# Cross-attention and product-key experts: one of four row sums moves from ScalarE to a VectorE multiply with accumulator

## The diff under test

Of the four down rows of a half head, VectorE multiplies rows 1 to 3 in one instruction as before, and row 0 in a second one that also sums the products over the 512 values into the first column of `hid`. ScalarE sums rows 1 to 3 only. The last half head of all, which is done row by row, is as it was.

```diff
             def products(t, par, j):
 
-                down = four(t * HALVES + j)[:, :, 0:D]
-                return dve.tensor_tensor(
-                    down, down, xn_ps[:, par, :].unsqueeze(1).to_broadcast([P, HALF, D]), ALU.mult)
+                down = four(t * HALVES + j)[:, 1:HALF, 0:D]
+                dve.tensor_tensor(
+                    down, down, xn_ps[:, par, :].unsqueeze(1).to_broadcast([P, HALF - 1, D]), ALU.mult)
+                first = four(t * HALVES + j)[:, 0, 0:D]
+                return dve.tensor_tensor_reduce(first, first, xn_ps[:, par, :], 1.0, 0.0, ALU.mult,
+                                                ALU.add, hid[:, j % RING, 0:1])
...
             def sums_of_products(t, j):
-                for k in range(HALF):
+                for k in range(1, HALF):
                     down = four(t * HALVES + j)[:, k, 0:D]
                     ins = act.activation(down, down, ACT.Copy, accum_out=hid[:, j % RING, k:k + 1])
                 ins.then_inc(ev["summed"], 1)
```

## The program it belongs to

```python
def _L0_ffn_ref(x, w_q, bn_gamma, bn_beta, keys, down_embed, up_embed):
    ...
    scores, pk = jax.lax.top_k(all_scores, TOPK)
    indices = jnp.take_along_axis(all_indices, pk, axis=-1)
    wd = down_embed[indices]
    wu = up_embed[indices]
    h = jnp.einsum('bnd,bnhkd->bnhk', x, wd)
    h = gelu_new(h)
    h = jax.nn.softmax(scores, axis=-1) * h
    out = jnp.einsum('bnhk,bnhkd->bnd', h, wu)
    return out
...
x = x + _L0_xattn_ref(_layernorm(x, axis=-1), ctx_1024, ctx_1024, mask_Bx1x1xS2_ff1, ...)
x = x + _L0_ffn_ref(_layernorm(x, axis=-1), ...)
```

## Where the time went without the edit

| what | value |
|---|---|
| median of 3 runs | 3551.35 us |
| the profiled execution's own time | 3548.39 us |
| its span in the profile | 3546.2 us |
| TensorE, busy share of the span | 84% |
| VectorE | 68% |
| ScalarE | 51% |
| GpSimd | 60% |
| stretch 2000 to 2500 us: VectorE busy | 339.27 us |
| same stretch: ScalarE busy | 261.81 us |
| same stretch: DMA busy share, rate | 0.95, 363 GB/s |

### Its profile

One profiled execution on the slowest core, in us unless ns is written; L12 is line 12 of the kernel. 1 busy time (PEld: TensorE's weight loads), 2 busy tenths in 40 slices (PEclk: granted clock), 3 DMA queues, 4 the chain that ended last, 5 costly groups with the idle time before them and its releaser, 6 DMA issues.

```text
span 3546.2 us, 35857 instructions
## 1 busy us (share of the span) xinstructions
PE 2964.0 (84%) x10310; PEld 1427.6 (40%) x10310; DVE 2410.5 (68%) x5229; ACT 1818.6 (51%) x5592; POOL 2142.5 (60%) x2224
## 2 busy tenths in 40 slices
PE   8999997878888788878878878878888888778877
PEld 6777674333333333333333333333333333333322
DVE  6888356676676676667667766766666766667665
ACT  3555215555555555555555555555555555555544
POOL 2555305666666666666666666666666666666665
PEclk9999999999999999889888999899999999889989
DMA  6222027999999999999999999999999999999998
GB/s 223 73 70 66 16 96 277 360 369 357 364 381 367 364 364 364 368 355 365 361 367 355 367 364 361 368 359 353 366 360 361 369 359 361 364 366 367 358 377 318
DMA packets 324862, 1133.08 MB, mean 320 GB/s; under 512 B 36331, under 2 KB 36971, under 8 KB 324024
## 3 DMA queue, kind: packets, MB, share of 16 engines
q0 software_dynamic: 294912, 1073.87, 79.5%
q1 hardware_dynamic: 29088, 56.41, 4.5%
q10 hardware_dynamic: 664, 0.50, 0.1%
HBM read 1113.87 MB, written 16.78 MB: 319 GB/s over the span
## 4 chain that ended last, share of the span: by engine, by line
PE 37%; issue 15%; POOL 11%; DMA 9%; another core or an unknown queue 8%; ACT 3%; DVE 3%; POOLq 0%; DVEq 0%; ACTq 0%
PE banks L1370 28%; POOL rows L783 9%; DMA rows<-in_table,expert_idx 8%; PE banks L1359 6%; ACT rows L1182 2%; POOL expert_more_rows L783 2%; DMA expert_more_rows<-in_table,expert_idx 1%; PE banks L1294 1%; DVE expert_diag L980 1%; DVE expert_top_i L889 0%; DVE expert_top_s L881 0%; PE banks L1306 0%; ACT expert_more_rows L1182 0%; DVE rows L966 0%
## 5 line engine op out<-in xcount | busy, mean ns | idle before, releaser
L783 POOL DMA_INDIRECT rows<-in_table,expert_idx x1708 | 1616.8, 947 | 915.4 <-issue 360.2
L1370 PE MATMUL banks<-rows,expert_diag 128*128 128x512 f32 x3408 | 1700.6, 649 | 488.0 <-issue 195.5
L1182 ACT ACTIVATE rows<-rows 128x512 f32<-128x512 f32 x1704 | 1049.9, 617 | 895.7 <-issue 478.9
L966 DVE TENSOR_TENSOR rows<-rows,banks 128x2048 f32<-128x2048 f32 x426 | 973.3, 2285 | 498.2 <-DMA rows<-in_table,expert_idx 421.0
L1370 PEld LDWEIGHTS banks<-rows,expert_diag 128*128 128x128 f32 x3408 | 691.7, 208 | 1447.3 <-issue 1091.7
L1359 PE MATMUL banks<-amat,expert_xnT 128*128 128x512 f32 x992 | 468.1, 595 | 12.8 <-remote 6.1
L783 POOL DMA_INDIRECT expert_more_rows<-in_table,expert_idx x340 | 322.2, 948 | 168.4 <-issue 83.3
L1370 PE MATMUL banks<-expert_more_rows,expert_diag 128*128 128x512 f32 x680 | 321.0, 616 | 50.9 <-issue 33.4
L980 DVE TENSOR_TENSOR expert_diag<-banks,expert_coef 128x512 f32<-128x512 f32 x511 | 347.4, 680 | 16.4 <-remote 9.6
L1182 ACT ACTIVATION_READ_ACCUMULATOR rows<-rows 128x1 f32 x1704 | 318.0, 187 | 0.5 <-issue 0.5
L972 DVE TENSOR_TENSOR expert_coef<-expert_act_h,expert_prob 128x4 f32<-128x4 f32 x511 | 80.9, 158 | 329.0 <-ACT expert_act_h L1188 125.0
(11 more groups left out here) (136 smaller groups left out, 2098.5 us busy)
## 6 DMA issues: line engine op xcount, KB each, us to landing
rows<-in_table,expert_idx POOLq DMA_INDIRECT x1708, 7.5
attention_xT_t<-in_x_T SPq DMA_DIRECT2D x32, 256.0 KB, 3.1
attention_x_t<-in_x SPq DMA_DIRECT2D x32, 256.0 KB, 3.1
x_dram<-rows SPq DMA_DIRECT2D x32, 256.0 KB, 2.0
rows<-x_dram SPq DMA_DIRECT2D x28, 256.0 KB, 6.9
out_y<-rows SPq DMA_DIRECT2D x28, 256.0 KB
expert_more_rows<-in_table,expert_idx POOLq DMA_INDIRECT x340
rows<-in_w_q SPq DMA_DIRECT2D x4, 1024.0 KB, 6.0
```

Of the source, the lines that this page charges most:

```text
L783: gather = pool.indirect_dma_start(four(n)[:, k, :], None, table[:, :], bass.IndirectOffsetOnAxis(ap=idx[:, t % 2, at:at + 1], axis=0), en ...
L966: return dve.tensor_tensor(down, down, xn_ps[:, par, :].unsqueeze(1).to_broadcast([P, HALF, D]), ALU.mult)
L1182: ins = act.activation(down, down, ACT.Copy, accum_out=hid[:, j % RING, k:k + 1])
L1370: mm = pe.matmul(out_ps[:, par, :], diag[:, j % RING, k, :], four(t * HALVES + j)[:, k, D:2 * D], start=(j == 0 and k == 0), stop=(j == HA ...
```

## A guess before measuring

Gathers were taken to set the order, with DMA busy 95 to 96%. VectorE's +15 to +35 us and ScalarE's -18 us at most were summed to 0 to +20, taken as +9: 3560 us, range 3528 to 3592.

## Timing with the edit

About level: a run takes 0.36% more time than it did.

The change makes the kernel slightly slower: 3563.26 us (median of 40 runs, 3551.63 to 3584.02) against 3551.24 us (median of 40 runs, 3542.09 to 3561.43). The ratio is 1.0036, 95% interval 1.0028 to 1.0044, or 12 us. The profiled execution after the change took 3550.97 us, less than any of those 40 runs (span 3548.9 us, before 3546.2 us), so its trace is read for where waits lie, and the time is taken from the runs.

The account below looks back on a forecast made before the run.

Parts of the forecast that it names:

- VectorE's side: VectorE's product and added multiply with accumulator, on each group's way twice: longer work costs +15 to +35 us.
- ScalarE's side: One sum of four fewer on ScalarE, mostly hidden; gives back some -18 us at most over 31 tiles.
- VectorE's term: Per half head, three-row product plus multiply with accumulator: 0.17 to 0.24 us more work, priced at +15 to +35 us.
- the ring of six groups: VectorE's added work, spread over six groups because VectorE waits much for data: 0.03 to 0.07 us a half head.
- ScalarE's term: Once a tile, where two table loads stretch ScalarE's path, missing sums give back about 0.6 us: -18 us at most.
- The way to the other side: VectorE's 0.96 us wait for ScalarE vanishes in 31 tiles, its addition hides in gather waits: -30 us; faster 0.25.

## Looking back

### Why the prediction was right, and where its mechanism was not

The prediction said 3560 us, +9 us, and gave slower 0.40 against 0.35 for the same. Measured were 3563 us, +12 us, a ratio of 1.0036. The two terms of its sum also had the right sign: VectorE's side costs, ScalarE's side gives something back. That the sum came so close is luck: it took 15 to 35 us for VectorE's side from longer work, which is worth almost nothing, where instructions that it didn't price cost 22 us, and took off up to 18 us for ScalarE's side where 8 us came back. (Its own terms add up to -3 to +17 us with the full 18 us taken off and to +35 us with none; it wrote 0 to +20.)

**The main cause.** The loss comes from the two more instructions that VectorE's datapath gets in each of 511 half heads, not from the time that their work takes. VectorE's half of the change alone, timed beside the whole change on one chip, cost 0.61% (22 us) where the change cost 0.40%. The product cut into three plain instructions, with no accumulator and with four sums on ScalarE, took 0.57% longer. Work made 0.29 us longer in the instruction that was there already took 0.09% longer.

**What carries the loss is less sure.** With the two instructions come stops: VectorE stands still before an instruction that waits for nothing the profile shows. In every kernel with two more datapath instructions they sum to 107 to 139 us between 700 and 3500 us, where the kernel before has 25 us. They bear on the time within a kernel too. Over 28 tiles in each of the eleven profiles, a tile (some 94 us) with 1 us more of stops than its kernel's mean took 0.2 to 0.4 us longer, by where the tile's border is drawn. By that, an estimate, the 83 us more in VectorE's half alone are worth 17 to 33 us, and 22 us were measured. And with the change TensorE waited 181.8 us for the diagonals instead of 136.1 us. Against it stands that on another chip VectorE's half alone cost 1.26% with 113 us of stops, and the three plain instructions 0.57% with 117 us. The stops were not removed by themselves in a kernel that kept the two instructions, and they are seen only in recorded executions.

**A rival that no run separates** is TensorE's granted clock. In the nine comparisons the mean clock of the runs moves with the time: from 0.0027 above the kernel before (ScalarE's saved sum alone, 0.22% faster) to 0.0065 below it (VectorE's half alone, 1.26% slower; 0.919 against 0.926). In the trace after the change, TensorE was idle for 3.15 us up to 1240.70 us. The granted clock fell within that pause and is 0.50 from 1239.8 to 1246.6 us, the 1.2 GHz level; the matmuls then start 0.85 us apart. From 1246.6 us, at a granted clock of 1.00, they start 0.43 us apart. So a late diagonal may cost more than its own delay, or the clock may be lower for another reason; in the two profiles of before and after it is the same (0.928 and 0.929).

**VectorE's term: the right size, the wrong reason.** The prediction added durations, 1.75 + 0.69 + 0.08 us against 2.285 us, and got 0.17 to 0.24 us more a half head, 85 to 120 us of work. Measured is 0.07 us (2.204 to 2.274 us from the start of the products to the start of the coefficients), because a VectorE instruction starts before the last one's record ends: 1.66 us after the start of a product of 1.74 us. In the page's busy time of VectorE it is 43 us (2410.5 to 2453.9). The step that failed comes next: this longer work was spread over the ring of six groups and priced at 15 to 35 us. With the products made 0.29 us longer and no instruction more, four times the change's 0.07 us, the kernel took 0.09% longer (-0.05 to 0.22%), 3 us. So 0.07 us is worth about 1 us, an estimate; VectorE's waits for gathers, which shrank by 92 us in that kernel, take most of such work up. The 22 us that VectorE's side does cost came with the two more instructions, to whose number the prediction gave no price.

**The Trainium skill on this.** "Runtime: NRT & Kernel Launch", section "Instruction fetch mechanics", says that each engine fetches its instructions in blocks through a queue of its own, and that the cost of this is mostly hidden. The profile shows queues for instructions; the one that the change bears on moved 116 packets before. Nothing here shows that the stops are fetching. Two instructions more for the sequencer alone also add to what is fetched (124 instruction packets on one queue against 116), yet had 56 us of stops and no more runs of them than before, and cost 0.21%. The runs of stops come about a tile apart, which is 173 VectorE datapath instructions and some 94 us, and nearly always in the same half heads, while 1022 instructions more or fewer change the packets by 8, so that a packet is fetched for every 128. The spacing of the runs is thus the tile's and not that of the packets.

**ScalarE's term: the mechanism right, the size too large.** The prediction held that ScalarE is mostly hidden and gives back at most 18 us, from one wait a tile where two table loads stretch it. (Of the stretch that it read for this, 2006.49 to 2012.43 us, one of the two loads lies ahead, and ScalarE stands still in it for 1.88 us.) With ScalarE's saved sum alone the kernel took 0.22% less, 8 us. The waits of VectorE for the GELU fell from 114.8 us (45 times) to 2.3 us (4 times) with the change. That is some 110 us of waits gone for 8 us of time. In the kernel with the saved sum alone one sees where they went: VectorE waited 15.3 us for the GELU, but before its coefficients and diagonals 259 us for TensorE's scores or for what the profile can't name, against 158 us before the change; its waits for gathers hardly moved (454 to 464 us).

After the change, ScalarE at the place where a tile's table loads come looks like this:

```profile
1069.77 0.63 ACT L1185 ACTIVATE rows<-rows 128x512 f32<-128x512 f32 x1 [1.84 <-issue]
...
1071.74 1.28 ACT L1191 ACT_TABLE_LOAD   x1
1073.04 0.21 ACT L1191 ACTIVATE expert_act_h<-expert_hid 128x4 f32<-128x4 f32 x1
...
1074.54 0.16 DVE L975 TENSOR_TENSOR expert_coef<-expert_act_h,expert_prob 128x4 f32<-128x4 f32 x1
```

The GELU ends at 1073.25 us, and VectorE takes its result at 1074.54 us without a wait.

**The way to the other side** was -30 us (3521 us, which lay below the prediction's own range), if the wait for ScalarE vanished in full and VectorE's added work was absorbed. Both did happen: the wait fell to 2.3 us, and the added 0.07 us is absorbed. It still wasn't faster, since the wait was worth 8 us and the two more instructions cost 22 us.

### What to carry to other kernels

To move work from an engine with slack to a busier one, count the instructions that the busier one gets as well as the time: two more short datapath instructions a round cost this VectorE stream 0.6%, while 0.29 us of longer work in an instruction it already had cost 0.09%, which can't be told from nothing. Price a chain of VectorE instructions by the distance of their starts in the timeline, not by the sum of durations. And compare the halves of a change on one chip: the same kernel lost 0.61% on one and 1.26% on another.

### What the runs showed of the hardware that was not expected

- VectorE can fall into short stretches in which any instruction, of 0.09 us or 0.69 us, starts 0.7 or 1.4 us after the last with nothing waited for. They came 6 times in 2800 us before the change and 29 times after it, nearly always in the same half heads of a tile: over all eleven profiles 10 of 1241 stops lie in half heads 2 to 5 and 11 to 14. What starts them stays open.
- Two semaphore increments in VectorE's stream that nobody waits for, 509 times over, cost 0.21% (0.09 to 0.32%), 7 us.
- Instruction packets are about 8.2 KB (0.95 MB in 116). With 1022 fewer ScalarE instructions they were 108, and with 1022 more VectorE instructions 124 or 125: some 128 instructions to a packet.
- The multiply with accumulator over 512 elements occupies VectorE for 0.61 us between starts, its record is 0.68 us long, and the read of the accumulator delays the next instruction by nothing that can be seen (both start at 1018.77 us).
